# Second attention pass: TensorE takes units in pairs, and the copy of column sums stands one exponential sooner

### What does this kernel compute?

```python
B, C, IC, H, W = (2, 64, 32, 96, 96)
n = h * w                                   # 9216 positions
g, theta, phi = proj(Wg, bg), proj(Wt, bt), proj(Wp, bp)
scores = jnp.einsum('bcn,bcm->bnm', theta, phi)
att = jax.nn.softmax(scores, axis=-1)
y = jnp.einsum('bnm,bcm->bcn', att, g)
o = jnp.einsum('bcn,oc->bon', y, Wo) + bo[None, :, None]
return o.reshape(b, c, h, w) + x
# layer 1: q, k, v of the new x, softmax over axis -2, v times it, + x
```

### What was edited?

TensorE's loop over units becomes one over pairs of units. For each pair it waits for the first exponential and issues scores two units ahead, does the same for the second, and then issues the products of both. At the start of a third the products of the pair come after the column sums have been copied out. On ScalarE that copy now stands before the fourth exponential of the third (i = 3) and no longer before the fifth (i = 4).

```diff
@@ -432,22 +432,21 @@
             pe.wait_ge(nm_lo, k + 1)
             nc.tensor.transpose(ps[0:TT, 6, 0:128], nmh[:, k * TT:(k + 1) * TT].bitcast(F32), ident[:, :])
             nc.tensor.transpose(ps[0:TT, 6, 128:256], nml[:, k * TT:(k + 1) * TT], ident[:, :]).then_inc(nm_t, 1)
-            for g in range(B_UNITS):
-                third, i = divmod(g, 2 * T)
-                pe.wait_ge(p_exp, g + 1)
-                if g + 2 < B_UNITS:
-                    scores0(g + 2)
-                if third and i == 0:
-                    continue
-                if third and i == 1:
+            for pair in range(B_UNITS // 2):
+                third, t = divmod(pair, T)
+                for g in (2 * pair, 2 * pair + 1):
+                    pe.wait_ge(p_exp, g + 1)
+                    if g + 2 < B_UNITS:
+                        scores0(g + 2)
+                if pair == 0:
+                    pe.wait_ge(nm_copied, 1)
+                if third and t == 0:
                     column_sums(third - 1)
                     pe.wait_ge(z_copied, third)
-                    products0(g - 1)
-                if g == 0:
-                    pe.wait_ge(nm_copied, 1)
-                products0(g)
-                if g == B_UNITS - 2:
+                products0(2 * pair)
+                if pair == B_UNITS // 2 - 1:
                     project_out(0)
+                products0(2 * pair + 1)
 
             def project_qk(k):
                 if k >= QK_BANKS:
@@ -603,7 +602,7 @@
                     maxima_out(THIRDS - 1, ps[:, 6, :]).then_inc(nm_copied, 1)
                 if third and i == 2:
                     products_out(third - 1)
-                if third and i == 4:
+                if third and i == 3:
                     sums_out(third - 1)
                 act.wait_ge(st_mm, g + 1)
                 if g >= P_SLOTS:
```

### What does the profiler show before the change?

One profiled execution on the slowest core, in us unless ns is written; L12 is line 12 of the kernel. 1 busy time (PEld: TensorE's weight loads), 2 busy tenths in 40 slices (PEclk: granted clock), 3 DMA queues, 4 the chain that ended last, 5 costly groups with the idle time before them and its releaser, 6 DMA issues.

```text
span 2024.1 us, 27509 instructions; the slowest of 8 cores (2014.2 to 2024.1 us)
## 1 busy us (share of the span) xinstructions
PE 1836.7 (91%) x10236; PEld 868.1 (43%) x10236; DVE 1904.6 (94%) x2181; ACT 1764.0 (87%) x2261; POOL 228.8 (11%) x369
## 2 busy tenths in 40 slices
PE   5999999989999999999999998888888888888887
PEld 2666666654444444444444444333333333333333
DVE  7999999999999899998999988999999999999998
ACT  3988888878888888888888878999999999999998
POOL 6111111120000000000000002111111111111111
PEclk7999999989999999999999999999999999999999
DMA  2000000000000000000000002000000000000000
GB/s 57 1 1 1 1 1 1 1 1 1 1 1 1 1 1 1 1 1 1 1 1 1 1 1 47 1 0 1 0 1 1 0 1 1 1 1 1 0 1 12
DMA packets 2655, 7.69 MB, mean 4 GB/s; under 512 B 424, under 2 KB 696, under 8 KB 2456
## 3 DMA queue, kind: packets, MB, share of 16 engines
q1 hardware_dynamic: 2520, 5.93, 1.2%
HBM read 2.90 MB, written 0.59 MB: 2 GB/s over the span
## 4 chain that ended last, share of the span: by engine, by line
DVE 29%; PE 14%; ACT 5%; issue 4%; DVEq 0%; ACTq 0%
DVE stat L755 27%; PE ps L382 6%; PE ps L391 6%; ACT ps L665 4%; ACT p_third L665 1%; PE ps L482 1%; DVE stat L787 1%; DVE stat L793 1%; DVE stat L829 1%; PE ps L396 0%; PE ps L467 0%; PE ps L423 0%; PE ps L527 0%; DVE z_sb L724 0%; PE ps L456 0%
## 5 line engine op out<-in xcount | busy, mean ns | idle before, releaser
L755 DVE TENSOR_REDUCE stat<-ps 128x1 f32<-128x1024 f32 x648 | 747.2, 1215 | 11.3 <-PE ps L482 11.2
L612 ACT ACTIVATE p<-ps 128x1536 f32<-128x1536 f32 x432 | 627.7, 1454 | 127.4 <-PE ps L382 127.4
L743 DVE TENSOR_TENSOR psum_p<-p,psum_p 128x1536 f32<-128x1536 f32 (+1 forms) x426 | 672.7, 1622 | 60.3 <-ACT p L612 47.5
L482 PE MATMUL ps<-psd,th 128*128 128x512 f32 x1296 | 471.4, 448 | 140.1 <-ACT ps L665 63.1
L665 ACT ACTIVATE ps<-ps,stat 128x1024 f32<-128x1024 f32 x432 | 470.2, 1088 | 17.5 <-DVE stat L755 17.5
L382 PE MATMUL ps<-th,ph 128*128 128x512 f32 x1296 | 416.6, 430 | 1.4 <-DVE part L712 1.4
L712 DVE CUSTOM_DVE_ANT_1 absd<-ps,absd 128x920 f32<-128x920 f32 (+1 forms) x360 | 381.7, 1115 | 12.1 <-PE ps L331 10.9
L331 PE MATMUL ps<-psd,th 128*128 128x460 f32 (+1 forms) x1440 | 377.1, 400 | 1.5 <-DVE part L712 0.7
L391 PE MATMUL ps<-p,gT 128*32 128x384 f32 x3456 | 368.4, 499 | 3.4 <-ACT z_sb L597 3.4
L482 PEld LDWEIGHTS ps<-psd,th 128*128 128x128 f32 x1296 | 195.4, 189 | 397.3 <-ACT ps L665 229.7
L570 ACT ACTIVATE absd<-ps 128x920 f32<-128x920 f32 (+1 forms) x360 | 322.7, 940 | 26.5 <-PE ps L331 12.6
(11 more groups left out here) (86 smaller groups left out, 651.8 us busy)
## 6 DMA issues: line engine op xcount, KB each, us to landing
x_sb<-x SPq DMA_DIRECT2D x9, 256.0 KB, 8.6
psd<-qk SPq DMA_DIRECT2D x6, 192.0 KB, 2.9
th<-qk SPq DMA_DIRECT2D x1, 576.0 KB, 6.7
w<-wpack SPq DMA_DIRECT2D x1, 531.0 KB, 6.1
out<-x_sb SPq DMA_DIRECT2D x2, 256.0 KB, 2.0
th<-qk SPq DMA_DIRECT2D x1, 384.0 KB, 4.6
th<-qk SPq DMA_DIRECT2D x1, 192.0 KB, 3.4
th<-nmT SPq DMA_DIRECT2D x6, 12.0 KB
```

Source lines behind the costliest of these rows:

```text
L482: mm = nc.tensor.matmul(buffer(r)[:, c, :], th[:, t * 128:(t + 1) * 128], psd[:, at:at + BANK], start=True, stop=True)
L612: nc.scalar.activation(p0[:, g % P_SLOTS, :], unit(g).rearrange("p a n -> p (a n)"), ACT.Exp)\
L743: nc.vector.tensor_tensor(total, mine, total, ALU.add).then_inc(p_summed, 1)
L755: nc.vector.tensor_reduce(stat[:, t % 2, NM + j:NM + j + 1], buffer(r).rearrange("p a n -> p (a n)"), AX.X, ALU.max, negate=True).then_inc ...
```

### How long did it take before?

| what | value |
|---|---|
| time, median of 3 runs | 2033.7 us (2025.91 to 2111.48) |
| span of the profiled execution, slowest core | 2024.1 us (cores 2014.2 to 2024.1) |
| TensorE matmul busy, whole span | 1836.7 us (91%) |
| VectorE busy | 1904.6 us (94%) |
| ScalarE busy | 1764.0 us (87%) |
| exponentials of the second pass (L612) | 432, 1454 ns each, 127.4 us of idle before them, put down to L382 |
| adds of the second pass (L743) | 426, 1622 ns each, 60.3 us of idle before them, put down mostly to L612 |
| granted TensorE clock from 500 to 1180 us | 1.00 |

### What was expected?

TensorE was taken as the bound before; in pairs, a loop with ScalarE gave 13.06 us per eight units, taken as 13.2 against 13.84. Over 54 groups that saved 35 us: 1999 us, 8 in 10 between 1985 and 2027.

### Faster or slower?

The kernel now needs 2.9% less time.

| what | before | after |
|---|---|---|
| time, median | 2029.81 us | 1969.63 us |
| ratio after to before | | 0.9713 (0.9678 to 0.9749) |
| span of the profiled execution, slowest core | 2024.1 us | 1964.6 us |
| span of one and the same core (core 5) | 2016.0 us | 1964.6 us |
| first to last exponential of the second pass, core 5 | 757.3 us | 705.3 us |

The kernel is faster by 60 us, 2.9%. The median of before is now that of four executions; the fourth took 2025.05 us. Some executions of either kernel have a lower granted clock on some cores and take longer (2111.48 us before and 2090.21 us after, which the medians count and the ratio leaves out), so the experiments are compared by cores whose clock was 1.00 in the second pass.

The account below looks back on a forecast made before the run.

Parts of the forecast that it names:

- a loop between ScalarE and TensorE: Second pass, pairs: first scores to exponential 1.00, two exponentials 2.91, second scores past products 2.31, handover 0.1; 6.3 us per two pairs.
- TensorE is the bound before, and pairs save part of its changes: Second pass: TensorE changes kind of matmul half as often, so a pair falls from 3.36 to about 2.96 us.
- ScalarE can't follow all the way: Second pass: second scores of a pair wait for the second exponential, so a pair takes 3.16 us, not about 2.96.
- handover: Second pass, in the loop of ScalarE and TensorE: the step after the second exponential, taken as 0.1 us.
- extra sums: Second pass: additional sums carried by two of every eight units, taken as 0.42 us per four pairs.
- VectorE as a floor at 12.99 us per eight units: Second pass: six adds of 1.757 us and two of 1.224 us sum to 12.99 us, just behind TensorE's 13.84.
- Rounding up for friction: Second pass: the forecast for eight units was raised from 13.06 to 13.2 us for some friction.
- The saving, forecast as 35 us: Second pass: 54 groups of eight units, each 0.64 us shorter, save 35 us.
- The boundaries between thirds change by a microsecond or two: Second pass: the two boundaries between its thirds were expected to change by a microsecond or two.
- The way to the other side: Second pass: handover of 0.6 us makes the loop 6.8 us, eight units 14.05 us, the kernel about 2045 us.

### Why was the prediction wrong, and where it was right?

The main cause of the result is what TensorE loses when it changes between the scores and the products. In pairs it makes two such changes per two units and no longer four, and a pair of plain units costs it 3.02 us and no longer 3.36 us. A run with the same pairs, but with a piece of the products put between the two scores, took 756.7 us from the first to the last exponential of the second pass; with the same piece put behind the scores it took 704.5 us; before and after the change it was 757.3 and 704.9 us. The first two runs issue the same matmuls after the same waits, and ScalarE runs its exponentials two at a time in both; only the place of the piece differs, and with it the number of changes.

The step of the prediction that failed is the pace of the changed kernel. It was put at 13.06 us for eight units by a loop between ScalarE and TensorE, and rounded up to 13.2 us. Measured are 12.79 us.

- **TensorE is the bound before, and pairs save part of its changes.** Right. The saving was estimated at 0.40 us per pair (0.26 us at the scores and 0.14 us at the products) and is about 0.33 us (0.19 and 0.14 us). This miss did not enter the forecast, since the loop with ScalarE was longer. The Trainium skill, "TensorEngine Tiling (Array Packing)", section "Key Properties", says that changing the tiling mode drains TensorE. The scores use 128 x 128 weights and the products 128 x 32, so the 0.33 us agree with it; but the two kinds of matmul differ in more than the tile, and no run took these differences apart.

- **ScalarE can't follow all the way, because the second scores wait for the second exponential.** Right as a mechanism. A run with exponentials over 1344 of 1536 columns went from 12.79 to 12.51 us per eight units.

- **The size of that loop: 6.3 us for two pairs, 13.06 us for eight units.** This term was mis-sized. Its parts were 1.00 us from the first scores to the first exponential, 2.91 us for two exponentials, 0.10 us of handover, and 2.31 us from the second scores past both products. These rows of the kernel after, core 5, show them:

```profile
720.79 1.80 PE L382 MATMUL ps<-th,ph 128*128 128x512 f32 x6
...
721.79 2.80 ACT L611 ACTIVATE p<-ps 128x1536 f32<-128x1536 f32 x2 [0.21 <-PE ps L382]
...
724.64 0.54 PEld L382 LDWEIGHTS ps<-th,ph 128*128 128x128 f32 x3 [0.16 <-ACT p L611]
...
726.97 1.80 PE L382 MATMUL ps<-th,ph 128*128 128x512 f32 x6
```

  They give 1.00, 2.80, 0.05 (724.59 to 724.64) and 2.33 us, together 6.18 us. Twice that and 0.44 us of extra sums are 12.80 us, against the 12.79 us measured. The largest miss is that two exponentials were taken as twice the duration of one, when back to back they overlap by 0.10 us. It could not be read off a steady stretch of before, where each exponential stood alone behind a wait; but it stood in the trace of before, core 0, at the boundary between thirds:

```profile
700.56 2.80 ACT L612 ACTIVATE p<-ps 128x1536 f32<-128x1536 f32 x2
```

- **VectorE as a floor at 12.99 us per eight units.** Wrong. That was a sum of durations. Adds in a row overlap, and in the run with shorter exponentials VectorE did the same adds in 12.51 us. A run in which every add covers only 1024 of 1536 columns kept the pace at 12.78 us. The floor did not enter the sum, but it made 13.06 us look safe, since nothing below 12.99 us seemed possible.

- **Rounding up for friction, from 13.06 to 13.2 us.** Wrong: there was none in the steady stretches. With the loop's error (0.27 us) this makes 0.41 us per eight units, or 22 us over the 54 groups. The saving, forecast as 35 us, would have been 57 us.

- **The boundaries between thirds change by a microsecond or two.** Too low. 54 x 1.05 us is 57 us, and the pass shrank by 52 to 53 us, so some 4 us went at the boundaries. About 3.5 us of it is the earlier copy of the column sums: the pairs with the copy at its old place took 701.4 us and not 704.9. Alone, on the kernel before, the earlier copy saved 0.9 us. With the pairs it puts off the fourth exponential of a third, VectorE starts its two reciprocals 1.44 us later, and ScalarE then waits up to 2.39 us for an add.

- **The time, 1999 us between 1985 and 2027, against 1969.63 us measured.** The range missed by 15 us, the forecast by 29 us. About 17 us of this are the second pass, where 35 us were forecast and 52 us came. Another 8 us are a core that started late in most of the runs of before: on the same core the spans were 2016.0 and 1964.6 us, 51.4 us apart, and the medians are 60 us apart. The last 4 us are the starting point: the forecast counted down from a median of 2033.7 us, which a fourth execution brought to 2029.81 us. The way to the other side that was named, a handover of 0.6 us from ScalarE to TensorE, did not occur: it took 0.05 us.

### What carries over to other kernels?

When TensorE is the bound and alternates between two kinds of matmul, compare what each group holds it for with what its columns need, and run two groups of a kind in a row where buffers allow. Here this brought TensorE 0.33 us per pair of units, by estimate 71 us over the 216 pairs. Of these 52 us arrived, because ScalarE's exponentials and the boundaries between thirds kept the rest. A sum of durations is no floor for an engine whose instructions stand back to back; take the time of a whole stretch of them from the trace, even from a rare place such as a boundary. And judge a small reordering again once its surroundings change: the earlier copy saved 0.9 us alone and cost 3.5 us beside the pairs.

### What did the runs show of the hardware that was not expected?

- Two exponentials over 1536 columns in a row take 2.80 us, one takes 1.45 us. Two adds of 1.76 us in a row take 3.43 us, and eight adds whose durations sum to 12.95 us end within 12.61 us.
- A change from scores to products and back costs TensorE about 0.33 us, though the records show TensorE busy all the while.
- In four of the runs, on two chips, some cores had a granted clock of 0.81 from the start of the second pass until after 600 us, while others, also of the same die, were at 1.00 with the same work. In the kernel with the pairs and the copy at its old place this made the pass 720.4 us on core 0 (433.5 to 1153.9) and 701.4 us on core 2. What sets it off was not tried.
